# Expert stage of a routed layer: 16 tiles of 256 slots and 7 of 128 in place of 23 tiles of 256

## The diff under test

The slots are counted in units of 128. An expert gets a tile of 256 slots for each full or more than half full 256 of its tokens, and a tile of 128 for a rest of at most 128. The program has places for 16 tiles of 256 and 7 of 128; a pool of places of one kind that is not needed takes over from the other, as `wrap` and `beyond` work out. The tiles run in seven rounds of 256, 256, 128, and two of 256 at the end. A tile of 128 runs its first layer with 128 moving columns. In its second layer the hidden rows are stationary and the weights move, 512 columns at a time, so the result has tokens on partitions; its bias is added by a matmul with ones, the GELU is one instruction per half, and the result is transposed on TensorE (eight transposes) and split into high and low parts for the third layer. The bias rows for that are split and stored to a scratch tensor at the stage's start. Each tile still loads and splits all 12 chunks of weights.

```diff
 TOP = 2
 J = (TOP * N - E) // T + E
-SLOTS = J * T
+FULLS = TOP * N // T
+HALVES = E - 1
+UNITS = 2 * FULLS + HALVES
+SB = UNITS + 1
+SLOTS = UNITS * P
 NB = N // P
-SB = SLOTS // P
 HC = HID // P
 BW = 2 * HC
...
+            dve.tensor_tensor(slot[:], rank_ps.rearrange("p (t e) -> p t e", e=E), before, ALU.add)
+            steps.link(dve.tensor_tensor(over[:], count.unsqueeze(2).broadcast_to([P, E, NB]),
+                                         iota_t[:].unsqueeze(1).broadcast_to([P, E, NB]), ALU.is_gt))
+
+            steps.link(dve.tensor_reduce(kinds[:].rearrange("p a e -> p e a"),
+                                         over[:].rearrange("p e (m a) -> p e a m", a=2), AX.X, ALU.add))
+            pairs, firsts = kinds[:, 1, :], kinds[:, 0, :]
+            steps.link(dve.tensor_tensor(firsts, firsts, pairs, ALU.subtract))
+            steps.link(dve.tensor_tensor(part_e[:], kinds[:].unsqueeze(2).broadcast_to([P, 2, E, E]),
+                                         lower[:].unsqueeze(1).broadcast_to([P, 2, E, E]), ALU.mult))
+            dve.tensor_scalar(limit[:], pairs, float(T), None, ALU.mult)
             steps.link(dve.tensor_reduce(cum[:], part_e[:], AX.X, ALU.add))
-
-            dve.tensor_tensor(past[:], iota_j[:].unsqueeze(2).broadcast_to([P, J + 2, E - 1]),
-                              cum[:, 1:E].unsqueeze(1).broadcast_to([P, J + 2, E - 1]), ALU.is_ge)
-            dve.tensor_tensor(slot[:], rank_ps.rearrange("p (t e) -> p t e", e=E), before, ALU.add).then_inc(own, 1)
-            steps.n += 1
-            steps.wait()
+            odd_before, pairs_before = cum[:, 0, :], cum[:, 1, :]
...
+            dve.tensor_scalar(even_at[:], pairs_before, float(T), None, ALU.mult)
+            steps.link(dve.tensor_tensor(total[:], pairs_before[:, E - 1:E], pairs[:, E - 1:E], ALU.add))
+            dve.tensor_scalar(ends[:, 0:E - 1], pairs_before[:, 1:E], 2.0, None, ALU.mult)
+            steps.link(dve.tensor_scalar(total[:], total[:], 2.0, 2.0 * FULLS, ALU.mult, ALU.max))
+            steps.link(dve.tensor_scalar(odd[:], odd_before, total[:, 0:1], None, ALU.add))
+            dve.tensor_copy(ends[:, E - 1:], odd[:, 1:E])
+            steps.link(dve.tensor_scalar(wrap[:], odd[:], float(UNITS), -(UNITS - 2.0 * (FULLS - 1)), ALU.is_ge, ALU.mult))
+            steps.link(dve.tensor_tensor(odd[:], odd[:], wrap[:], ALU.add))
+            steps.link(dve.scalar_tensor_tensor(shift[:], odd[:], float(P), limit[:], ALU.mult, ALU.subtract))
+            dve.tensor_tensor(past[:], iota_j[:].unsqueeze(2).broadcast_to([P, J, 2 * (E - 1)]),
+                              ends[:].unsqueeze(1).broadcast_to([P, J, 2 * (E - 1)]), ALU.is_ge)
+            steps.link(dve.tensor_tensor(shift[:], shift[:], even_at[:], ALU.subtract))
+            dve.tensor_scalar(beyond[:], iota_j[:], total[:, 0:1], -(E - 1.0), ALU.is_ge, ALU.mult)
+            steps.link(dve.tensor_tensor(in_odd[:], slot[:], limit[:].unsqueeze(1).broadcast_to([P, NB, E]), ALU.is_ge))
             dve.tensor_reduce(tile_f[:], past[:], AX.X, ALU.add)
-            steps.link(dve.scalar_tensor_tensor(slot[:], cum[:].unsqueeze(1).broadcast_to([P, NB, E]), float(T),
-                                                slot[:], ALU.mult, ALU.add))
-            dve.tensor_copy(tile_i[:], tile_f[:]).then_inc(tiles_made, 1)
+            dve.tensor_tensor(slot[:], slot[:], even_at[:].unsqueeze(1).broadcast_to([P, NB, E]), ALU.add)
+            steps.link(dve.tensor_tensor(in_odd[:], in_odd[:], shift[:].unsqueeze(1).broadcast_to([P, NB, E]), ALU.mult))
+            steps.link(dve.tensor_tensor(slot[:], slot[:], in_odd[:], ALU.add))
+            dve.tensor_tensor(tile_i[:], tile_f[:], beyond[:], ALU.add).then_inc(tiles_made, 1)
...
+        h2_row = sp.sb("h2_row", [P, HID])
...
+        def narrow(k):
+            return k == HALF
+
+        def wide(k):
+            return P if narrow(k) else T
+
+        def blocks(k):
+            return 1 if narrow(k) else TS
+
         @block.gpsimd
         def _(pool):
+            def units(t):
+                r, k = t // PER, t % PER
+                return [2 * FULLS + r] if narrow(k) else [2 * (2 * r + k) + i for i in range(TS)]
...
             def gather(t):
-                for i in range(TS):
-                    at = t * TS + i
+                for i, unit in enumerate(units(t)):
                     pool.indirect_dma_start(rows[:, i, :], None, xns,
-                                            bass.IndirectOffsetOnAxis(ap=list_i[:, at:at + 1], axis=0)
+                                            bass.IndirectOffsetOnAxis(ap=list_i[:, unit:unit + 1], axis=0)
                                             ).then_inc(rows_loaded, 16)
 
             gather(0)
             make_identity(pool, sp, ident, made)
+            pool.memset(ones[:].bitcast(F32), 1.0).then_inc(made, 1)
             y_free.start(pool)
+            pool.dma_start(b2_raw[:], b2).then_inc(b2_read, 16)
             for t in range(J):
                 if t + 1 < J:
                     pool.wait_ge(x_turned, t + 1)
                     gather(t + 1)
+                if t == 0:
+                    pool.wait_ge(b2_read, 16)
+                    pool.tensor_copy(b2_hi[:], b2_raw[:]).then_inc(b2_split, 1)
+                    pool.wait_ge(b2_split, 1)
+                    pool.tensor_tensor(b2_lo[:], b2_raw[:], b2_hi[:].bitcast(F32), ALU.subtract).then_inc(b2_split, 1)
+                    pool.wait_ge(b2_split, 2)
+                    for part, src in ((0, b2_hi), (1, b2_lo)):
+                        pool.dma_start(b2s[:, part, :], src[:].bitcast(F32)).then_inc(b2_put, 16)
                 y_moved.wait(pool, t + 1)
-                pool.dma_start(ys[t * T:(t + 1) * T, :].rearrange("(s p) d -> p s d", p=P), y_rows[:]
+                first, n = units(t)[0], len(units(t))
...
+            def next_tile(r, k):
+
+                t, n = r * PER + k, (k + 1) % PER
+                at = r + FULLS if narrow(n) else r * 2 + (k + 1 if n else 2)
+                e = sync.value_load(tile_e[0:1, bass.ds(at, 1)], min_val=0, max_val=E - 1)
...
+                if narrow(n):
+                    sync.dma_start(b2_row[:].bitcast(F32), b2s[bass.ds(e, 1)].rearrange("a s n -> (a s) n")
+                                   ).then_inc(b2_loaded, 16)
+                else:
+                    sync.dma_start(b2_t[:], bias_s[e, :, HC:2 * HC]).then_inc(b2_loaded, 16)
...
+            sync.wait_ge(b2_put, 32)
+            with sync.Fori(0, ROUNDS) as r:
+                for k in range(PER):
+                    next_tile(r, k)
+            next_tile(ROUNDS, 0)
...
-            def second_layer(t, half, between=None):
+                    if between and m == 3:
+                        between()
+
+            def second_layer(r, k, half, between=None, later=None):
+                t = r * PER + k
                 for c in range(HC):
                     if half == 0:
                         h1_ready.wait(pe, t * HC + c + 1)
                         split.wait(pe, t * CH + W2C + c + 1)
-                    for m in range(half * HH, half * HH + HH):
-                        ins = part(l2_ps[m // 2][:, m % 2, :], weights(W2C + c, m * P), (h1_hi[:, c, :], h1_lo[:, c, :]),
-                                   c == 0 and m % 2 == 0, c == HC - 1)
-                        if c == HC - 1 and m % 2:
-                            ins.then_inc(l2_full, 1)
-                        elif half and m == HC - 1:
+                    if narrow(k):
+                        out, at = l2_ps[half][:].rearrange("p a n -> p (a n)"), slice(half * NT, (half + 1) * NT)
+                        ins = part(out, (h1_hi[:, c, 0:P], h1_lo[:, c, 0:P]),
+                                   (w_hi[:, W2C + c, at], w_lo[:, W2C + c, at]), c == 0, False)
+                        if half and c < HC - 1:
                             ins.then_inc(w2_used, 1)
+                        if c == HC - 1:
+                            pe.wait_ge(b2_loaded, t * 16 + 16)
+                            pe.matmul(out, ones[:], b2_row[:, at], start=False, stop=True, skip_group_check=True
+                                      ).then_inc(l2_full, HH // 2)
+                    else:
+                        for m in range(half * HH, half * HH + HH):
+                            ins = part(l2_ps[m // 2][:, m % 2, :], weights(W2C + c, m * P),
+                                       (h1_hi[:, c, :], h1_lo[:, c, :]), c == 0 and m % 2 == 0, c == HC - 1)
+                            if c == HC - 1 and m % 2:
+                                ins.then_inc(l2_full, 1)
+                            elif half and m == HC - 1:
+                                ins.then_inc(w2_used, 1)
                     if between and c == 1:
                         between()
-
-            def third_layer(t):
+                    if later and c == 4:
+                        later()
+
+            def turn_hidden(r, half):
```

(232 more changed lines are left out.)

18 lines of the change are left out of this document (5 added, 13 removed).

## What the kernel has to compute

```python
scores = jnp.einsum('bnd,ed->bne', x, expert_tokens)
_, topk_idx = jax.lax.top_k(scores, TOP_K)          # TOP_K = 2
for i in range(num_expert):                         # 8
    w = jnp.mean((topk_idx == i).astype(x.dtype), axis=-1, keepdims=True)
    h = gelu(x @ W1[i] + b1[i])                     # 256 -> 1024
    h = gelu(h @ W2[i] + b2[i])                     # 1024 -> 1024
    outputs = outputs + (h @ W3[i] + b3[i]) * w     # 1024 -> 256
```

## Where the time went without the edit

| | before |
|---|---|
| time, median of 3 | 2568.76 us (2565.53 to 2569.22) |
| profiled execution: its own time | 2569.09 us |
| profiled execution: span | 2567.3 us |
| TensorE busy, share of the span | 2248.3 us, 88% |
| VectorE busy | 1919.8 us, 75% |
| ScalarE busy | 1540.3 us, 60% |
| GpSimd busy | 329.1 us, 13% |
| expert stage, about | 930 to 1730 us of the span |

### One profiled run, no edit

The page is one execution under the profiler, slowest core; times in us unless marked ns, Lnnn a source line. Parts: engine busy times, 40 slices in busy tenths (PEclk is TensorE's granted clock), DMA queues, the critical chain, the costliest instruction groups (busy, mean ns, idle before and its releaser), DMA issues. The chain is left out here.

```text
span 2567.3 us, 49422 instructions
## 1 busy us (share of the span) xinstructions
PE 2248.3 (88%) x14660; PEld 1971.9 (77%) x14660; DVE 1919.8 (75%) x3506; ACT 1540.3 (60%) x2751; POOL 329.1 (13%) x401
## 2 busy tenths in 40 slices
PE   7699899998996759999999999987879888993787
PEld 6488687787875659999999999985757777772665
DVE  5799899898995566766666666743458888894887
ACT  3399798897993336666566666643357667772221
POOL 1230110200001000000000000005021111111200
PEclk9799999999998869999999999998879999996898
DMA  7621222212107655555666565537565545535100
GB/s 247 213 75 38 74 63 65 55 39 67 38 25 238 234 210 194 196 204 203 212 217 204 198 212 199 191 107 239 185 168 118 123 112 124 119 83 188 50 9 17
DMA packets 229926, 356.26 MB, mean 139 GB/s; under 512 B 80144, under 2 KB 138276, under 8 KB 229744
## 3 DMA queue, kind: packets, MB, share of 16 engines
q1 hardware_dynamic: 212368, 311.07, 38.6%
q0 software_dynamic: 9696, 30.56, 3.6%
q10 hardware_dynamic: 7680, 12.59, 2.1%
HBM read 272.33 MB, written 77.47 MB: 136 GB/s over the span
## 5 line engine op out<-in xcount | busy, mean ns | idle before, releaser
L954 DVE TENSOR_TENSOR a_pt_lo<-a_t,a_pt_hi 128x512 fp32r<-128x512 f32 x768 | 502.0, 685 | 77.6 <-ACT a_pt_hi L866 71.8
L866 ACT ACTIVATE a_pt_hi<-a_t 128x512 fp32r<-128x512 f32 x768 | 432.4, 597 | 186.6 <-PE a_t L788 153.3
L788 PE MATMUL a_t<-a_ident,a_p 128*128 128x128 f32 x3072 | 434.2, 280 | 27.7 <-DVE a_pt_lo L954 26.6
L859 ACT ACTIVATE a_p<-a_s,a_nmax 128x1024 f32<-128x1024 f32 x384 | 427.8, 1114 | 44.3 <-DVE a_nmax L946 34.4
L788 PEld LDWEIGHTS a_t<-a_ident,a_p 128*128 128x128 f32 x3072 | 361.2, 142 | 115.1 <-DVE a_pt_lo L954 43.2
L1616 PE MATMUL e_l<-e_h_hi,e_w_hi 128*128 128x256 f32 x1472 | 410.2, 279 | 0.0
L1617 PE MATMUL e_l<-e_h_lo,e_w_hi 128*128 128x256 f32 x1472 | 408.4, 277 | 0.0
L1618 PE MATMUL e_l<-e_h_hi,e_w_lo 128*128 128x256 f32 x1472 | 408.2, 277 | 0.0
L801 PE MATMUL a_o<-a_pt_hi,a_vz 128*128 128x512 f32 x768 | 341.0, 444 | 7.5 <-issue 6.2
L1758 DVE TENSOR_TENSOR e_w_lo<-e_raw,e_w_hi 128x1024 fp32r<-128x1024 f32 x276 | 321.1, 1218 | 12.3 <-ACT e_w_hi L1685 12.3
L946 DVE CUSTOM_DVE_ANT_0 a_s<-a_s,a_bias 128x1024 f32<-128x1024 f32 x256 | 313.1, 1224 | 6.0 <-PE a_s L777 4.4
(11 more groups left out here) (348 smaller groups left out, 4073.7 us busy)
## 6 DMA issues: line engine op xcount, KB each, us to landing
e_raw<-in_L_ffn_W_dram SPq DMA_DIRECT2D x276, 512.0 KB, 5.2
a_ks<-k1s SPq DMA_DIRECT2D x64, 256.0 KB
a_ks<-k0s SPq DMA_DIRECT2D x192, 64.0 KB
k1s<-r_k_hi SPq DMA_DIRECT2D x8, 1024.0 KB, 4.2
k1s<-r_k_lo SPq DMA_DIRECT2D x8, 1024.0 KB, 7.0
v1s<-g_v_st SPq DMA_DIRECT2D x8, 1024.0 KB, 5.3
a_qs<-q1s SPq DMA_DIRECT2D x64, 128.0 KB
a_kl<-k1s SPq DMA_DIRECT2D x32, 256.0 KB
```

Of the source, the lines that this page charges most:

```text
L788: ins = pe.transpose(t_ps[t % 2][:, u * P:(u + 1) * P], p[j % NP][:, u, t * P:(t + 1) * P], ident[:])
L859: act.activation(p[j % NP][:, t, :], s_ps[t % 2][:], ACT.Exp, bias=nmax[:, jb, t:t + 1], scale=-1.0, accum_out=sums[:, jb, t:t + 1]).then_ ...
L866: act.activation(pt_hi[t % NB4][:], t_ps[t % 2][:], ACT.Copy).then_inc(hi_moved.sem, 1)
L954: dve.tensor_tensor(pt_lo[t % NB4][:], t_ps[t % 2][:], pt_hi[t % NB4][:].bitcast(F32), ALU.subtract).then_inc(lo_moved.sem, 1)
```

## Timing with the edit

New time over old: 0.9922, so faster.

| | before | after |
|---|---|---|
| time, median | 2568.99 us (2565.53 to 2573.89, 4 runs) | 2549.28 us (2545.19 to 2551.14, 4 runs) |
| ratio, 95% interval | | 0.9922 [0.9903, 0.9940] |
| profiled execution: span | 2567.3 us | 2548.6 us |
| TensorE busy | 2248.3 us | 2184.2 us |
| first to last output add of the expert stage | 983.3 to 1725.1: 741.8 us | 990.2 to 1705.9: 715.7 us |

What follows compares the result with a forecast made beforehand. TensorE was taken to bound the expert stage. Per round 15.2 - 6.8 - 1.5 - 0.9 = 6 us, 42 us in seven, less about 4 for routing and bias: 2569 - 38 = 2531 us, range 2492 to 2560 us.

Steps and rivals of the forecast that it cites:

- TensorE work taken out of the small tile: Expert stage: 17 us by columns, less about 2 for transposes and bias matmuls; 15 us per small tile, 106 in all.
- wait for rows, within the small tile: Gather queued on GpSimd behind a store: 13.7 us against 7 us of matmuls, a new 6.8 us wait in seven rounds.
- wait for rows, in the tile after: After a small tile VectorE reaches the output add late, some 1.5 us more per round.
- turn of the hidden rows: Turning the small tile's hidden rows adds about 1 us of chained waits, 0.9 in the per-round sum.
- routing and start, once: Longer slot arithmetic in routing and the loading of the second bias give back about 4 us.
- TensorE sets the pace in this stage: Expert stage: TensorE busy 34.00 us of 34.00 at granted clock 1.00; ScalarE and VectorE, 20.81 and 22.73 us, have room.
- the gain would not come whole: Expert stage: of 106 us less TensorE work, 6 us per round are left, 42 us in seven.
- A side remark: Kernel before, expert stage: TensorE already waits 18.2 us over 18 tiles for gathered rows.
- the small tile's work shrinks with its columns: Seven of 23 tiles: 48 matmuls of 128, 48 of 512, 24 of 256 replace 288 of 256; 17 us by columns.
- with the gather hidden the time would be near 2475 us: Expert stage: if the gather of a tile's rows is hidden after all, the time is near 2475 us.
- The strongest way to a slower kernel: Shorter tiles: weight loads bunch up, gathers land later, chunk splits fall behind; 8 us more per round, about 2587 us; slower 0.06.

## Review

### Why the forecast had the right direction and twice the size

The main cause, outright: making seven tiles small took about 12 us per round from TensorE, but it also took away the work behind which the gather of the next tile's rows was hidden. TensorE then waited 5.9 us in every round (41.6 us in seven) for rows whose gather is queued behind a store, and ran at half clock for 2.8 to 5.7 us after it (2.2 us more per round, 15.4 in seven). With the gather moved ahead of the store the changed kernel took 2499.25 us, 0.9705 of the kernel before, where the change alone had 0.9922; so the place of the gather cost some 56 us of a possible 76. The gain of 19.7 us is what was left.

| per round of three tiles, us | forecast | measured |
|---|---|---|
| TensorE work taken out of the small tile | -15.2 | about -12.0 (0.3 in the first layer, 11.0 in the second, 2.7 in the third, less some 2.0 for the added transposes and bias matmuls) |
| wait for rows, within the small tile | +6.8 | +5.9 (41.6 / 7) |
| half clock after that wait | none | +2.2 (15.4 / 7) |
| wait for rows, in the tile after | +1.5 | +0.4 (1.11 + 0.38 + 0.31 + 1.14, over 7) |
| turn of the hidden rows | +0.9 | no wait of its own seen |
| sum | -6.0 | -3.7 ((741.8 - 715.7) / 7; the rows above add to -3.5) |
| routing and start, once | +4 | +4.9 |

- That TensorE sets the pace in this stage, and that less work on it pays: right. With the gather out of the way three tiles took 90.4 us on the mean, against 102.1 us before the change and 98.3 with it (from the first output add to the 22nd, over 7).
- That the gain would not come whole, because the gather stands behind the store of the output: right, and nearly in size. 13.7 us from the end of the third layer to the landed rows less 7 us of work gave 6.8 us; the trace shows 5.6 to 6.4. A side remark in it was misread: the old kernel did not wait 18.2 us for rows over 18 tiles. That figure adds the matmul row (12.3 us, 8.75 of it at the first tile) and the weight-load row (5.9 us) of one engine. The sum did not use it.
- That the small tile's work shrinks with its columns: this step failed for the first layer. There weights are stationary, and matmuls of 128 columns start 0.111 us apart, those of 256 columns 0.113 to 0.118. The layer costs 48 x 0.111 = 5.3 us and not half of 5.6, so 2.5 us of the forecast 15.2 were never there. With 256 columns put back there the kernel took 0.9928 of the time before, the same as with 128 (0.9922). In the second layer the weights move and the 512 columns start 0.233 us apart: 48 of them take 11.2 us, where 192 of 256 columns took 22 us. So that layer's turn-over, and not the smaller tile by itself, is where most of the work went; a small tile without the turn-over was not run. The Trainium skill, on the page "TensorE: Matmul & The Clock Gate", section "LDWEIGHTS (loading the stationary operand)", gives P/1.2 ns for loading P columns of weights, whatever the contraction; for 128 columns that is an estimate of 107 ns. The spacing of 111 ns is near that as a floor, but the profile's own weight loads in this layer are 0.19 us long and overlap, starting 0.111 us apart like the matmuls. That the load and nothing else sets the spacing was not separated by a run.
- That with the gather hidden the time would be near 2475 us: too low. With the gather ahead of the store the ratio of 0.9705 is 2493 us on the scale of 2569, and the 2.5 us per round that the first layer did not give (17.5 us in seven) are about what is missing.
- The clock after the wait was missing from the sum. After each wait of 5.6 to 6.4 us the granted clock was 0.50 for 2.8 to 5.7 us. With 5 us of useless matmuls put into the wait, it stayed at 1.00 and the kernel was 12 us faster (ratio 0.9874 against 0.9922). Waits of about 1 us, as in the tile after, did not lower it: the transposes behind them took 0.66 us. The Trainium skill, on the same page, section "What's actually happening", says that the clock is throttled by default and released by activity. The trace agrees, with 0.50 behind the long waits and 1.00 in the other stretches of the rounds.
- The wait in the tile after was put too high, at 1.5 us for 0.4, and the turn of the hidden rows too, at 0.9 us for no wait seen. That the wait before it gave ScalarE and VectorE time for the turn fits one run: with the gather moved ahead, TensorE waited for the GELU of the hidden rows in four rounds, 2.0 us in all.
- Luck had a part. The two steps that failed, the first layer and the clock, come to about 5 us per round, nearly the whole 6 us that the forecast left. Three waits put too high (6.8 for 5.9, 1.5 for 0.4, 0.9 for none) gave back 2.9 us of it. That the sum came out at half its size, and inside the range, is owed to these errors of opposite sign.
- Routing: from the first running sum to the finished list of slots 20.1 us became 23.4, and from the first gather to the first output 54.3 became 55.9, 4.9 us together, so the 4 us were about right. The first output came 6.9 us later in all; the other 2.0 us lie ahead of the first running sum and were not explained.

The strongest way to a slower kernel, weight loads that fall behind, did not come. With the gather moved ahead and the rows' wait gone, TensorE waited for no split weights in the rounds.

### What to carry to other kernels

When work is taken from the engine that sets the pace, list the transfers that its work hid, with the length of each chain from release to landing, and compare each with what is left between; a chain that fitted 14 us of work with nothing to spare became a 6 us wait at 7 us of work. Add what the clock costs behind such a wait. Look at the order in a queue before the size of the transfer: moving the gather ahead of a store that it did not depend on was worth 56 us here and nothing in the kernel before. Do not take the cost of a matmul as falling with its columns without measuring it: with a new stationary operand for each, 128 moving columns took 0.111 us here and 256 took 0.113 to 0.118, while 512 took 0.233, so the gain came from letting the larger operand move. When a sum of idle time is read, see whether it adds two rows of one engine: 104.2 us stood for 55.2 us of waiting.

### What was not expected of the hardware

- A wait of 5.9 us on TensorE cost 8.1 us on the mean, since the clock was at half for 2.8 to 5.7 us behind it; 44 useless matmuls in each such wait made the kernel 12 us faster.
- At granted clock 1.00 the same matmuls of 256 columns ran at two rates, 152 and 146 in 17 us (0.113 and 0.118 us from start to start), for many microseconds at a stretch. The faster one began with a tile's third layer and ended at the next transposes, in 18 of 20 tiles of the kernel before. With the gather's waits taken out of that kernel no tile reached it, both stretches held 147, and the kernel was not faster (1.0019 [1.0005, 1.0033]). What switches between the two is open.
